# Third attention: where POOL makes the output weights' low part, and where the last heads' high part stands among the exponentials

## The diff under test

On POOL, the low part of the output weights is no longer made at the end of the step that enters a key head, behind that step's `normalise`, but in the following step, behind both `rotate` instructions. This holds for key heads 1 to 3; that of head 0 stays where it was. On ACT, the high part of the last two heads moves in front of head 1's second exponential, in all 16 units.

```diff
         def step(cur, nxt, edge, renew):
             rotate(nxt.n)
+            if cur.inner == 0 and cur.n:
+                wo_low(cur.outer)
             if renew:
                 ahead.gpsimd_weights(pool, nxt.outer + 1)
             normalise(nxt.n)
-            if edge:
-                wo_low(nxt.outer)
...
-        def exps(n, heads):
+        def exps(n, heads, tiles=TILE_COLS):
             for h in heads:
-                for t, cols in TILE_COLS:
+                for t, cols in tiles:
...
             heads_high(n, 2)
-            exps(n, (0, 1))
+            exps(n, (0,))
+            exps(n, (1,), TILE_COLS[:1])
             heads_high(n, 3)
+            exps(n, (1,), TILE_COLS[1:])
             exps(n, range(2, REP))
```

## The program it belongs to

```python
h = _rmsnorm(hidden_states, ln1_w)
q = (h @ Wq).reshape(B, S, NH, HD)
k = (h @ Wk).reshape(B, S, KVH, HD)
v = (h @ Wv).reshape(B, S, KVH, HD)
q = _rope(q, pos)
k = _rope(k, pos)
k = jnp.repeat(k, rep, axis=2)
v = jnp.repeat(v, rep, axis=2)
scores = jnp.einsum('bhqd,bkhd->bhqk', q, k) / jnp.sqrt(jnp.float32(HD))
scores = jnp.where(causal[None, None], scores, jnp.float32(-1000000000.0))
attn = jax.nn.softmax(scores, axis=-1)
o = jnp.einsum('bhqk,bkhd->bqhd', attn, v).reshape(B, S, NH * HD) @ Wo
x = resid + o
```

## Where the time went without the edit

| | |
|---|---|
| median of runs | 1348.36 us (1347.51 to 1350.36) |
| the profiled execution's own time | 1348.68 us, its span 1346.9 us |
| PE matmul busy | 1203.6 us (89%) |
| DVE / ACT / POOL busy | 921.5 / 737.7 / 494.3 us |
| third attention, 857 to 886 us: PE / DVE / ACT / POOL busy | 28.56 / 23.61 / 18.74 / 10.63 of 29.00 us |
| same, 924 to 955 us, with the start of the last key head | 27.40 / 24.51 / 19.57 / 16.01 of 31.00 us |
| one exponential (L1559), mean of both forms, 256 of them | 446 ns |
| low part of the output weights (L1488), 4 of them | 4551 to 4598 ns |

### Profiler output for the unedited kernel

How to read it: one execution, slowest core, us unless ns; L and a number is a source line. 1 busy time by engine, 2 the same in 40 slices (tenths; PEclk the granted TensorE clock), 3 DMA queues, 4 the chain that set the end, 5 groups by cost and what they waited for, 6 DMA issues and landing times. The chain is left out here.

```text
span 1346.9 us, 22203 instructions
## 1 busy us (share of the span) xinstructions
PE 1203.6 (89%) x7996; PEld 1043.8 (77%) x7998; DVE 921.5 (68%) x2488; ACT 737.7 (55%) x1830; POOL 494.3 (37%) x666
## 2 busy tenths in 40 slices
PE   2788579999689999799999998999996799999998
PEld 1566347888578778689888998988895688888887
DVE  7699783444667877788778888877885644444444
ACT  1488343333278888557765656776555333333332
POOL 3455342222156455344643344464333122222221
PEclk8899778999889999999999999999998899999999
DMA  7000011222021000000100010000001223333331
GB/s 302 1 2 2 1 53 44 79 79 67 0 81 40 1 1 1 1 33 1 40 4 30 1 40 32 1 1 1 1 1 32 90 95 109 110 110 110 109 110 59
DMA packets 18940, 63.26 MB, mean 47 GB/s; under 512 B 2888, under 2 KB 4488, under 8 KB 17168
## 3 DMA queue, kind: packets, MB, share of 16 engines
q1 hardware_dynamic: 18832, 61.85, 12.9%
HBM read 60.63 MB, written 1.21 MB: 46 GB/s over the span
## 5 line engine op out<-in xcount | busy, mean ns | idle before, releaser
L1014 POOL TENSOR_TENSOR f_w_lo<-f_stage,f_w_hi 128x768 fp32r<-128x768 f32 x49 | 90.7, 1852 | 319.8 <-ACT f_w_hi L1040 319.8
L1494 POOL TENSOR_TENSOR ga_prob<-ga_prob,ga_rinv 128x128 f32<-128x128 f32 (+1 forms) x256 | 120.2, 506 | 178.1 <-DVE ga_rinv L1638 178.1
L1174 DVE TENSOR_TENSOR f_silu_weighted<-bank,f_wb 128x512 f32<-128x512 f32 x96 | 66.4, 691 | 136.4 <-ACT bank L1070 130.6
L84 PE MATMUL bank<-f_h_hi,f_w_hi 128*128 128x512 f32 x392 | 155.5, 397 | 0.0
L86 PE MATMUL bank<-f_h_hi,f_w_lo 128*128 128x512 f32 x392 | 155.4, 397 | 0.0
L85 PE MATMUL bank<-f_h_lo,f_w_hi 128*128 128x512 f32 x392 | 154.6, 394 | 0.0
L1078 ACT ACTIVATE f_act_hi<-bank 128x512 fp32r<-128x512 f32 x98 | 58.6, 598 | 162.2 <-DVE bank L1178 162.2
L1180 DVE TENSOR_TENSOR f_act_lo<-bank,f_act_hi 128x512 fp32r<-128x512 f32 x98 | 67.7, 691 | 72.6 <-ACT f_act_hi L1078 72.6
L1559 ACT ACTIVATE ga_prob<-ga_prob,ga_nmax 128x128 f32<-128x128 f32 (+1 forms) x256 | 112.6, 446 | 1.5 <-DVE ga_nmax L91 1.5
L84 PE MATMUL bank<-f_w_hi,f_act_hi 128*128 128x256 f32 x392 | 110.9, 283 | 2.7 <-DVE f_act_lo L1180 2.7
L86 PE MATMUL bank<-f_w_hi,f_act_lo 128*128 128x256 f32 x392 | 111.3, 284 | 0.0
(11 more groups left out here) (338 smaller groups left out, 3810.6 us busy)
## 6 DMA issues: line engine op xcount, KB each, us to landing
f_wb<-f_w_rows SPq DMA_DIRECT2D x40, 512.0 KB, 4.0
f_stage<-in_f_weights SPq DMA_DIRECT2D x49, 384.0 KB, 3.1
ga_stage_w<-in_ga_w SPq DMA_DIRECT2D x4, 1280.0 KB, 5.5
ga_stage_wo<-in_ga_wo SPq DMA_DIRECT2D x4, 1024.0 KB, 4.8
la_wo<-in_la_wo SPq DMA_DIRECT2D x1, 2048.0 KB, 15.7
x<-in_x SPq DMA_DIRECT2D x1, 1024.0 KB, 5.0
la_ctxT<-in_ctxT SPq DMA_DIRECT2D x1, 1024.0 KB, 7.1
qa_mask<-in_mask SPq DMA_DIRECT2D x1, 1024.0 KB, 10.8
```

The source lines that it names most:

```text
L84: pe.matmul(out, ah, bh, start=start, stop=False, skip_group_check=True)
L1014: pool.tensor_tensor(w_lo[j][:], stage[j][:], w_hi[j][:].bitcast(F32), ALU.subtract).then_inc(s_lo, 1)
L1174: dve.tensor_tensor(sgw[:], GATE[c][:], wb[r % NWB][:, c * CH:(c + 1) * CH], ALU.mult).then_inc(s_sgw, 1)
L1494: pool.tensor_tensor(prob[:, h, cols], prob[:, h, cols], rinv[:, h, t:t + 1].broadcast_to([P, cols.stop - cols.start]), ALU.mult).then_inc ...
```

## On the chip

The kernel needs nearly the same time, 0.25% more.

The kernel took 1350.11 us after the change (median of 15 runs, 1349.22 to 1355.06) against 1347.70 us before (15 runs): a ratio of 1.0025 with an interval of 1.0014 to 1.0035, so it is slower by 0.25%, or 3.4 us (the medians alone are 2.4 us apart; the ratio weighs all runs). The profiled execution took 1352.06 us, its span 1350.3 us.

A forecast was written before the change was run, and what follows sets the result against it. The prediction took TensorE to bound the third attention, busy 28.56 of 29 us in an ordinary step. It summed +4 and -3.3 us to about zero, leaned a little to the gain, and forecast 1348.0 us, range 1343.0 to 1352.0.

The forecast's parts named there:

- the gain of the second part: Last heads' low part, third attention: PE's 0.44 us wait shortened by an estimated 0.25 us in some 13 steps, -3.3 us.
- The first part: Three steps beginning a key head: first rope freed, second held off by POOL's low part, 1.3 us lost each, +4 us.
- The strongest way to a faster kernel: POOL's moved subtraction hides behind the second rope and most of PE's three 2.3 us waits goes: about 1341 us.
- The first loss: POOL's later low part of the output weights: 1.3 us lost in each of three steps, +4 us.
- the second term: ACT's earlier high part of the last two heads: 0.25 us won in some 13 steps, -3.3 us.

## Afterwards

### Why the prediction was right or wrong

**The main cause.** The kernel got slower by 3.4 us (ratio 1.0025, 1.0014 to 1.0035), and most of it, 2.7 us, comes from the new order on ACT: with that alone the ratio is 1.0020 (1.0010 to 1.0031), and ordinary steps are about 0.18 us longer. DVE executes its list in order. In that list the reciprocal of head 1's row sums stands ahead of the last heads' low part, and it needs both exponentials of head 1. The change puts the high part in front of the second exponential, so ACT starts the high part 0.4 us earlier, but the reciprocal waits 0.50 us, and the low part behind it starts 1.84 us after PE has begun the turn of these heads instead of 1.63 us. PE's wait for it grows from 0.44 to 0.63 us. With the reciprocal moved behind the low part as well, the same order on ACT makes ordinary steps 0.36 to 0.38 us shorter than before, and the kernel faster (ratio 0.9979, 0.9968 to 0.9990).

**The step that failed: the gain of the second part.** The second part of the change is the new order on ACT. For it the prediction took 0.25 us won in some 13 steps (-3.3 us), from PE's wait of 0.44 us for the last heads' low part, the overtaken exponential (0.45 us), and the maxima that DVE has to finish. It counted DVE's work ahead of the low part, but not what that work waits for: the reciprocal there depends on the very exponential that was moved behind. The term was +2.7 us, with the other sign, and it was called the surer of the two. The gain itself was there to be had: with the reciprocal moved as well, ordinary steps won 0.36 us.

**The first part: the mechanism held, the size was too large.** The first part is POOL's low part of the output weights, made one step later. The prediction expected 1.3 us lost in each of the three steps that begin a key head: the first rope comes free, but the low part then runs beside the second rope and holds that off. With POOL's move alone two of them were 0.43 and 0.77 us longer and the third, at a lowered clock in both kernels, 0.14 us: 1.3 us in all instead of 4 (by the whole kernel 0.8 us, not clear of zero: ratio 1.0006, 0.9994 to 1.0017). As foreseen, the rotation and the first rope are freed, POOL's low part starts behind the second rotation, and the second rope's first product, beside it, takes 4.34 us instead of 1.34 us. What was off: the first rope ends 2.4 us earlier, not 1.5 (8.66 us after the start of the output weights' high part on ACT, against 11.08). The prediction named only the rope's cosine product as held off, 2.57 us and now 1.38; the sine product behind it was held off too, 1.98 us and now 0.75, and POOL's rotation starts 2.6 us earlier, not 1.6. So the second rope begins earlier, and it ends only 0.6 us later than before (18.04 against 17.46 us, counted the same way; 0.8 us in the step from 8 to 9), not 1.5.

**Which of the two new waits matters.** With the low part moved, PE waits 2.3 to 2.6 us for the low part itself in each of these three steps, which looks like the cost. But when half of the output took the high part twice, so that PE did not wait there, the steps that begin the last and the third key head took 32.15 and 32.40 us, no less than the 32.08 and 32.37 us with the move alone: a wait of 2.76 and 3.0 us stood at the turn of the key, behind the rope. The held-off rope is enough to set these steps; whether the late low part alone would do so too was not tried.

**The strongest way to a faster kernel** that the prediction named, about 1341 us if DVE and POOL share better than it had read from the trace, did not happen. DVE's cosine product, of two SBUF tensors, took 4.34 us instead of 1.34 us beside POOL's subtraction and ended 1.2 us after it, as if begun when that ended; DVE's subtractions from a bank beside the same POOL instruction took their usual 1.28 us for two. The Trainium skill, page "SBUF — State Buffer", section "SBUF: two separate sides", describes the pair of ports that DVE and GpSimd share as an exclusive lock, which a DVE instruction with two SBUF inputs needs when GpSimd reads SBUF. The trace agrees: the product with two SBUF inputs was held off by 3.0 us, the subtractions with one were not.

**The sum.** The predicted time, 1348.0 us, is 2.1 us below the measured 1350.11 us, and the measured one lies inside the range. A sum of about zero was forecast from +4 and -3.3 us (+0.7 us as they stand; the forecast leant to the gain); what was measured was +0.8 to +1.3 and +2.7 us. The first loss was put about 3 us too high, and the second term came out 6 us worse than forecast, so that the errors partly cancelled: that the time is so near is luck. More than 0.2% slower, which is what came, had been given a chance of 0.15.

### What to carry to other kernels

Moving an instruction ahead on one engine moves the ones it overtakes back. Before counting the gain, follow each overtaken result to the engine that reads it and see what stands behind that reader in the reader's own list; here the overtaken exponential was awaited by a small reciprocal right in front of the instruction that was to be sped up, and both lists had to be changed together. A wait that vanishes from the trace can come back under another name: compare the step's length, not the wait, and when two things come late together, take away one of them to see which sets the step.

### What the runs showed of the hardware

The granted clock of TensorE scatters between executions of nearly the same work, and each fall to the lower level costs about 1.5 us, near half of what the change cost. The step from 8 to 9 took 31.60 us before and 31.75 us with the new order on ACT alone, both at 1.00, and 33.28 us at 0.95 with the reciprocal moved as well. Among the steps from unit 1 to unit 15 of the profiled executions, one fall was seen before, two after, one with either part alone, two with half of the output without the low part, and three with the reciprocal moved.

Each of these falls came at the end of one of PE's waits of 2.2 us or more, or within 1.5 us behind it, but the length of the wait does not tell which waits are followed by one. In the kernel after, waits of 2.34 and 2.62 us (steps 4 to 5 and 8 to 9) were followed by one, another wait of 2.34 us (12 to 13) was not. With the low part's move alone the wait of 2.63 us was not followed by a fall and one of 2.34 us was; with half of the output without the low part, waits of 2.76 us were and one of 3.0 us was not. What decides it was not tried.

Whole executions scatter by more than the change costs even where nothing was edited: the stretch ahead of the third attention's first key (ACT L1548) took 569.0 to 573.6 us in the six profiled executions. The distances from step to step are the steadier measure: the ordinary step from 10 to 11 took 28.96 us in each of the three kernels with ACT's old order.
